# Gate arithmetic in the head, the modulation rows spread by ScalarE's transfers, and all expert weights copied by VectorE

### What does this kernel compute?

```python
mod = (silu(c) @ wmod).reshape(4, 6, 1, 128)
sa, ca, ga, sb, cb, gb = (mod[:, n] for n in range(6))
ga = (2 * (ga >= 0) - 1) * maximum(abs(ga), 0.25)      # gates kept off zero
gb = (2 * (gb >= 0) - 1) * maximum(abs(gb), 0.25)
h = layernorm(x) * (1 + ca) + sa
q, k, v = h @ Wq.T + bq, h @ Wk.T + bk, h @ Wv.T + bv
x = x + ga * (softmax(q @ k.T) @ v)
h = layernorm(x) * (1 + cb) + sb
top_w, top_i = top_k(softmax(h @ w_router), 2)
y = sum over the two chosen experts e: top_w * (gelu(h @ w1[e] + b1[e]) @ w2[e] + b2[e])
out = x + gb * y
```

### What does the change do?

The gate arithmetic moves from attention step 1 to the head of VectorE's program. ScalarE, not GpSimd, writes the modulation rows, after its eviction in round 5 of the head, and issues the broadcast read after step 0. The w1 copy in DRAM and its transfers go; VectorE copies w1 for all tiles: tiles 0 to 2 in attention steps 29 to 31, tile t + 2 in tile t after that. The register loaded for a copy also serves the bias addition of that tile.

```diff
-W1_DMA, W1_BUF = 16, 7
+FETCH_STEP = {NT - 3: 0, NT - 2: 1, NT - 1: 2}
...
 # SyncE
-            sp.wait_ge(s("w1_joined"), 1)
-            sp.dma_start(w1_dram.rearrange("(e p) h -> p e h", p=P), w1_sb[:]).then_inc(s("w1_written"), 16)
...
-            for t in range(W1_BUF):
-                load_w1(t)
...
-                if what == "tile" and 1 <= n and n + W1_BUF - 1 < W1_DMA:
-                    load_w1(n + W1_BUF - 1)
 # GpSimd
-            def spread_mods():
-
-                pool.wait_ge(s("mod_row_ready"), 1)
-                nc.gpsimd.dma_start(mod_dram, mod_r.rearrange("p j f -> p (j f)")).then_inc(s("mod_out"), 16)
-                pool.wait_ge(s("mod_out"), 16)
-                nc.gpsimd.dma_start(mod_b[:].rearrange("p b j f -> p (b j f)"), mod_dram.rearrange("(o b) f -> o (b f)", o=1)
-                                    .to_broadcast([P, B * 4 * D])).then_inc(s("mod_in"), 16)
...
                 if what == "attend":
                     attend(n)
-                    if n == 0:
-                        spread_mods()
 # ScalarE
             for n in range(8):
                 round_of(("P", 0, n))
+                if n == 5:
+                    act.wait_ge(s("mod_row_ready"), 1)
+                    act.dma_start(mod_dram, mod_r.rearrange("p j f -> p (j f)")).then_inc(s("mod_out"), 16)
             for what, n in ORDER:
                 if what == "attend":
                     attend(n)
+                    if n == 0:
+                        act.wait_ge(s("mod_out"), 16)
+                        act.dma_start(mod_b[:].rearrange("p b j f -> p (b j f)"), mod_dram.rearrange("(o b) f -> o (b f)", o=1)
+                                      .to_broadcast([P, B * 4 * D])).then_inc(s("mod_in"), 16)
...
-                    if t < W1_DMA:
-                        act.wait_ge(s(f"w1_in_{t % W1_BUF}"), 16 * (t // W1_BUF + 1))
-                    else:
-                        act.wait_ge(s("tile_weights"), t - W1_DMA + 1)
+                    act.wait_ge(s("tile_weights"), t + 1)
 # VectorE
             def attend(i):
...
-                if i == 1:
-                    clamp()
...
             def tile(t):

-                if W1_DMA <= t + 2 < ALL_TILES:
-                    if t + 2 == W1_DMA:
-                        dve.wait_ge(s("w1_joined"), 1)
+                if 3 <= t + 2 < ALL_TILES:
                     dve.wait_ge(s("gelu_ready"), t)
                     fetch(t + 2)
...
-                    if t - 1 not in expert:
-                        expert[t - 1] = load_expert(dve, t - 1)
...
             dve.wait_ge(s("blank_ready"), 1)
+
+            gates = mod_r[:, 0:4:3]
+            dve.wait_ge(s("mod_row_taken"), 1)
+            nc.vector.tensor_scalar(mod_r[:, 2], mod_r[:, 2], 1.0, None, ALU.add)
+            link(nc.vector.tensor_scalar(sgn_r, gates, 0.0, 2.0, ALU.is_ge, ALU.mult))
+            link(nc.vector.scalar_tensor_tensor(gates, gates, -1.0, gates, ALU.mult, ALU.max))
+            link(nc.vector.tensor_scalar(gates, gates, 0.25, None, ALU.max))
+            nc.vector.scalar_tensor_tensor(gates, sgn_r, -1.0, gates, ALU.add, ALU.mult).then_inc(s("mod_row_ready"), 1)
             for n in range(2, 8):
                 round_of(("P", 0, n))
             for what, n in ORDER:
                 if what == "attend":
                     attend(n)
+                    if n in FETCH_STEP:
+                        if n == NT - 3:
+                            dve.wait_ge(s("w1_joined"), 1)
+                        fetch(FETCH_STEP[n])
 # TensorE
-                    if t < W1_DMA:
-                        pe.wait_ge(s(f"w1_in_{t % W1_BUF}"), 16 * (t // W1_BUF + 1))
-                    else:
-                        pe.wait_ge(s("tile_weights"), t - W1_DMA + 1)
+                    pe.wait_ge(s("tile_weights"), t + 1)
```

More of the change, by code:

```diff
@@ L327, in build @@
         xT = sb("xT", [P, 3, P])
-        w1_early = qk[:, 0].rearrange("p a b -> p (a b)")[:, 0:W1_BUF * (HID + HB)].bitcast(F32).rearrange("p (n h) -> p n h", h=HID + HB)
-        def w1_of(t):
-            return w1_early[:, t % W1_BUF] if t < W1_DMA else w1_t[:, t % 3]
         blank_rows = h_parts[:].rearrange("p a b -> p (a b)")[:, 0:BLANK_ROWS * ROW].bitcast(F32)
@@ L346, in build @@
         slot_runs = slots_dram.rearrange("(n j) r -> n (j r)", j=BLANK_ROWS)
-        w1_dram = nc.dram_tensor("w1_biased", (E * P, HID + HB), F32, kind="Internal").ap()
         mod_dram = nc.dram_tensor("mods", (B, 4 * D), F32, kind="Internal").ap()
@@ L352, in build @@
             "ident_ready w_loaded x_first x_loaded c_loaded qkv_bias_loaded router_loaded wmod_loaded mod_row_mm mod_row_taken mod_row_ready mod_out mod_in "
-            "w1_loaded w1_joined w1_written w1_in_0 w1_in_1 w1_in_2 w1_in_3 w1_in_4 w1_in_5 w1_in_6 w2_loaded bias_loaded "
+            "w1_loaded w1_joined w2_loaded bias_loaded "
             "mod_mm mod_ready c_exp_ready c_silu_ready wT_mm wT_hi_ready wT_lo_ready "
@@ L429, in load_row @@
                 return sp.value_load(row_i[0:1, t:t + 1], min_val=0, max_val=NSLOT + (UNUSED - 1) * P)
[L431 to L439, removed]
             def load_tile(t):
@@ L730, in tile @@
                         ins = nc.scalar.activation(gT[:, t % 2, j * P:(j + 1) * P], ps_h(t)[:, j * P:(j + 1) * P],
-                                                   ACT.Gelu_apprx_tanh, bias=w1_of(t)[:, HID + j:HID + j + 1])
+                                                   ACT.Gelu_apprx_tanh, bias=w1_t[:, t % 3][:, HID + j:HID + j + 1])
                     ins.then_inc(s("gelu_ready"), 1)
@@ L1001, in choices @@
                         choose(g)
[L1003 to L1011, removed]
             def attend(i):
@@ L1341, in tile @@
                         pe.wait_ge(s("gelu_ready"), t - 1)
-                    if t < W1_DMA:
-                        pe.wait_ge(s(f"w1_in_{t % W1_BUF}"), 16 * (t // W1_BUF + 1))
-                    else:
-                        pe.wait_ge(s("tile_weights"), t - W1_DMA + 1)
+                    pe.wait_ge(s("tile_weights"), t + 1)
                     for j in range(HB):
-                        ins = nc.tensor.matmul(ps_h(t)[:, j * P:(j + 1) * P], w1_of(t)[:, j * P:(j + 1) * P], xT[:, t % 3],
+                        ins = nc.tensor.matmul(ps_h(t)[:, j * P:(j + 1) * P], w1_t[:, t % 3][:, j * P:(j + 1) * P], xT[:, t % 3],
                                                start=True, stop=True)
```

### What does the profiler show before the change?

The page is one execution under the profiler, slowest core; times in us unless marked ns, Lnnn a source line. Parts: engine busy times, 40 slices in busy tenths (PEclk is TensorE's granted clock), DMA queues, the critical chain, the costliest instruction groups (busy, mean ns, idle before and its releaser), DMA issues.

```text
span 344.8 us, 8731 instructions
## 1 busy us (share of the span) xinstructions
PE 316.1 (92%) x2488; PEld 298.1 (86%) x2488; DVE 247.2 (72%) x921; ACT 196.2 (57%) x516; POOL 164.0 (48%) x190
## 2 busy tenths in 40 slices
PE   6963999998999999999999999989999999999970
PEld 4852989996898988989999989889999999999960
DVE  5795478899799987899976757645444445679866
ACT  2532565445643556435455756666676767887870
POOL 6021200222004676127873677777777754455550
PEclk9998799999999999999999999999999999999995
DMA  6489600000600101201832276524333326475624
GB/s 193 127 229 337 170 2 0 2 2 3 245 2 9 41 23 56 62 11 54 245 97 64 55 205 163 155 73 139 98 91 90 85 76 181 147 207 157 196 78 130
DMA packets 41039, 37.06 MB, mean 107 GB/s; under 512 B 9245, under 2 KB 33181, under 8 KB 40865
## 3 DMA queue, kind: packets, MB, share of 16 engines
q1 hardware_dynamic: 35264, 25.66, 27.9%
q0 software_dynamic: 4672, 10.58, 9.0%
q10 hardware_dynamic: 1056, 0.26, 0.3%
HBM read 21.69 MB, written 14.26 MB: 104 GB/s over the span
## 4 chain that ended last, share of the span: by engine, by line
PE 65%; DVE 21%; DMA 5%; issue 4%; DVEq 2%; ACT 1%; SPq 1%; POOL 0%
PE ps_t L1364 15%; PE ps_s L1347 15%; PE ps_o L1274 12%; PE ps_t L1288 6%; DVE nmax L1016 3%; PE ps_s L1182 3%; PE ps_s L1184 3%; PE ps_s L1183 3%; PE ps_s L1331 2%; DVEq L392 2%; DMA mods<-pT 2%; DVE h_f L827 2%; DVE h L787 1%; PE ps_m L1239 1%; DMA pT<-in_L_wmod_dram 1%
## 5 line engine op out<-in xcount | busy, mean ns | idle before, releaser
L601 POOL DMA_INDIRECT pairs<-pT,dst_i x71 | 70.5, 993 | 39.8 <-DVE pT L1121 29.4
L730 ACT ACTIVATE probs<-ps_s,w_t 128x128 f32<-128x128 f32 x220 | 63.0, 369 | 28.3 <-DVE w_t L1091 16.9
L580 POOL DMA_INDIRECT slots<-h,slot_i x64 | 62.5, 977 | 34.6 <-issue 17.7
L1364 PE MATMUL ps_t<-w_sb,probs 128*128 x568 | 75.7, 276 | 2.2 <-DVE pT L1121 1.7
L1364 PEld LDWEIGHTS ps_t<-w_sb,probs 128*128 128x128 f32 x568 | 69.1, 192 | 3.4 <-issue 3.4
L1274 PE MATMUL ps_o<-v_sb,pT 128*128 128x128 f32 x512 | 64.1, 280 | 1.7 <-DVE x_sb L872 1.7
L1274 PEld LDWEIGHTS ps_o<-v_sb,pT 128*128 128x128 f32 x512 | 62.2, 196 | 3.7 <-DVE x_sb L872 2.5
L694 ACT ACTIVATE probs<-ps_s,nmax 128x1024 f32<-128x1024 f32 x32 | 35.6, 1112 | 41.4 <-DVE nmax L1016 41.4
L1347 PE MATMUL ps_s<-xT,w_t 128*128 128x128 f32 x440 | 58.2, 275 | 0.2 <-DVE w_t L1091 0.2
L1347 PEld LDWEIGHTS ps_s<-xT,w_t 128*128 128x128 f32 x440 | 53.5, 192 | 0.4 <-issue 0.3
L554 POOL TENSOR_TENSOR rstd<-var,mhalf 128x4 f32<-128x4 f32 x16 | 16.5, 1036 | 75.4 <-DVE var L781 66.5
(11 more groups left out here) (195 smaller groups left out, 448.1 us busy)
## 6 DMA issues: line engine op xcount, KB each, us to landing
xs<-slots SPq DMA_DIRECT2D x71, 65.0 KB
qk<-w_biased SPq DMA_DIRECT2D x16, 258.0 KB, 4.0
pT<-pairs SPq DMA_DIRECT2D x7, 512.0 KB, 4.1
w_biased<-w_sb SPq DMA_DIRECT2D x1, 2064.0 KB, 7.1
w_sb<-in_L_ffn_w_dram SPq DMA_DIRECT2D x1, 2048.0 KB, 15.7
out_dram<-x_sb SPq DMA_DIRECT2D x7, 256.0 KB
x_sb<-in_L_attn_x_dram SPq DMA_DIRECT2D x3, 512.0 KB, 3.8
pairs<-pT,dst_i POOLq DMA_INDIRECT x71
```

What stands on the lines that cost most here:

```text
L580: nc.gpsimd.indirect_dma_start(out=slots_dram, out_offset=bass.IndirectOffsetOnAxis(ap=slot_i[:, k, first + t:first + t + 1], axis=0), in_ ...
L601: nc.gpsimd.indirect_dma_start(out=y_dram, out_offset=bass.IndirectOffsetOnAxis(ap=dst_i[:, u, 0:1], axis=0), in_=y_sb[:, u], in_offset=No ...
L730: ins = nc.scalar.activation(gT[:, t % 2, j * P:(j + 1) * P], ps_h(t)[:, j * P:(j + 1) * P], ACT.Gelu_apprx_tanh, bias=w1_of(t)[:, HID + j ...
L1364: ins = nc.tensor.matmul(ps_y(t - 1), gT[:, (t - 1) % 2, j * P:(j + 1) * P], w[:, bass.ds(at + j * D, D)], start=(j == 0), stop=(j == HB - 1))
```

### How fast was the old version?

| what | value |
|---|---|
| median of 3 runs | 346.27 us (345.13 to 346.9) |
| the profiled execution's own time | 346.58 us |
| its span | 344.8 us |
| TensorE busy | 316.1 us (92%) |
| VectorE busy | 247.2 us (72%) |
| ScalarE busy | 196.2 us (57%) |
| GpSimd busy | 164.0 us (48%) |
| TensorE busy from 30 to 35 us, granted clock | 1.09 us, 0.76 |
| TensorE from 35 to 40 us, granted clock | 5.00 us, 0.55 |
| TensorE from 200 to 230 us | 28.2 of 30 us |
| VectorE from 200 to 230 us | 18.5 of 30 us |
| gate arithmetic on VectorE (L1007 to L1011) | 22.64 to 24.25 us |
| VectorE idle in the head before 14.47 us | 1.16 us |

### What was predicted before the run?

It took GpSimd's wait to bound early attention and VectorE's chain the first sixteen expert tiles, with TensorE 94% busy. Sum: 346.3 - 6 (stall) + 0.5 (attention copies) + 4 (tile copies) = 344.8 us, between 341 and 349.

### Faster or slower?

The edit saved 2.4% of the run time.

| what | before | after |
|---|---|---|
| median | 346.30 us (345.13 to 346.90, 4 runs) | 337.83 us (337.74 to 337.88, 4 runs) |
| profiled execution, its span | 346.58, 344.8 us | 337.86, 336.1 us |
| scores of step 0, step 4 read (L1016, now L974) | 18.97, 41.29 us | 19.03, 33.04 us |
| TensorE from 200 to 230 us | 28.2 us busy | 28.7 us busy |
| VectorE from 200 to 230 us | 18.5 us busy | 21.4 us busy |

The ratio is 0.9759, 95% interval 0.9733 to 0.9785: faster by 8.5 us, outside the predicted range of 341 to 349.

What follows compares the result with a forecast made beforehand.

Steps and rivals of the forecast that it cites:

- both places where the change acts: Early attention, predicted to gain 6 us, and the first sixteen expert tiles with the last attention steps, predicted to lose 4.5.
- the stall that goes: Early attention: GpSimd stands still 4.99 us until its DRAM write lands; VectorE idles 4.21 us, TensorE behind it.
- I put the gain at 5 to 7 us, 6 in the middle: Attention steps 1 to 4: gate arithmetic in the head and ScalarE's write save 6 us; all later attention moves up.
- The wait for [the broadcast's] landing should shrink too: Early attention: the broadcast goes out some 8 us sooner, shortening the wait for its landing; no separate size given.
- Each copy adds 0.4 to 0.6 us, 6.5 us for thirteen: First sixteen expert tiles: VectorE copies cost 6.5 us; about 2.4 us of its waiting absorbs part, leaving 4.
- the three copies in attention: Last attention steps: three w1 copies on VectorE cost about 0.5 us together.
- No wait of TensorE ends with [the expert weights'] transfers, so I count nothing: Expert weights no longer written and read through DRAM: transfers are freed, but the gain is counted as nothing.
- The way to the other side: Broadcast queues behind 4 MB of weights, halving the gain; thirteen copies count in full: 350 us; chance of slower 0.23.

### Why was the prediction wrong?

The prediction expected 344.8 us and the kernel took 337.83. It named both places where the change acts and the stall that goes. It missed two terms, both towards slower: the copies, which it charged 4.5 us and which cost nothing on balance, and the stall, which it took for 6 us and which was worth 7.2 us by the medians and 8.25 in the traces.

- **The main cause.** The kernel got faster because the modulation rows are written and spread early enough that nobody waits for them. With this part alone the kernel took 338.37 us beside 345.61, 7.2 of the 8.5 us; with the copies alone it took 345.56. In the traces of the kernels before and after the lead is 8.25 us at attention step 4 and 8.71 at the last expert addition. The time came from three things: 1.4 us of gate arithmetic out of step 1, 4.2 us of waiting for GpSimd, and 2.6 us of TensorE running at the lower clock behind the stall; the last is as long as that only in the one trace of the kernel before.
- **"I put the gain at 5 to 7 us, 6 in the middle", for the stall of attention steps 1 to 4: undersized.** It held the arithmetic and the wait, which are 5.6 us together in the trace, and left out the clock, though the profile showed TensorE at 0.55 from 35 to 40 us. When the kernel before was given 46 transposes of no use to keep TensorE busy during the stall, and the stall was left in place, the clock stayed at 1.00 and step 4 came 4.88 us behind step 3 instead of 7.52. The trace of before overstates this piece: another execution with the same stall needed 6.19, and the transposes gained 1.4 us by the medians. The Trainium skill, "TensorE: Matmul & The Clock Gate", Part 1, says that the gated clock is the default, that activity releases it, and that how many matmuls run slow differs from run to run. The traces agree: the granted clock was 0.50 behind the stall, for 4 us in one execution and from 34 us to between 36 and 38 in another.
- **"The wait for [the broadcast's] landing should shrink too": right, and it was needed.** When only GpSimd's wait was moved, behind the power of the variance that VectorE stood waiting for, VectorE waited 6.34 us for the broadcast and the kernel took 344.83 us beside 345.61. The early write is what removes both waits. Whether the engine that issues it matters is open in part: with GpSimd writing early in ScalarE's place the kernel took 340.73 us beside 346.07, 2.4 us more than the 338.37 with ScalarE issuing. Two traces, one with each engine, whose first scores are both read at 21.3 us instead of 19.0, agree within 0.1 us in the attention steps, so the difference lies in front of them; what lengthened that part was not found.
- **"Each copy adds 0.4 to 0.6 us, 6.5 us for thirteen", of which 4 us were to stay on the path, with 0.5 us more for the three copies in attention: this is the step that failed.** With the copies alone the kernel took 345.56 us beside 345.61, a ratio of 0.9971 to 1.0027, where this step asks for about 350. The step did see that one of two register reads falls away, but it mis-sized the copy and left the way back at nothing.
  - The size: in the kernel before, two additions without a copy between them were 0.77 us apart, 0.48 of it idle time for the read. With a copy and its read in place of that read they are 0.90 apart: the copy starts before the addition in front of it has ended, and only 0.12 us of idle time (0.27 in a later pair, also 0.90 apart) are left behind it. That is 0.13 us for such a pair, and more where a read stands in front of other work. The three copies in attention cost 0.8 us of the lead, and together with them it fell by 1.9 us up to tile 12, from 8.25 to 6.31, and not by 4.5.
  - The way back: at tiles 13 to 15 the kernel before already had a copy and two reads to a tile, and the changed kernel has one read less. There the lead grew by 1.3, 0.6 and 1.0 us, to 9.27, and settled at 8.60 where TensorE sets the pace again. The sum held no term for this.
  - The balance is 0.35 us of gain in this pair of traces, too little for the medians to show.
- **How much hung on sharing the read.** With a read of its own put back in front of the first sixteen additions the changed kernel took 347.51 us, 9.7 us more and slower than before. So copies that do not share the read cost about 8.7 us (347.51 beside 346.07, in spite of the 7.2 us that the early spread gains), more than the prediction feared, and eat the whole gain of the early spread. The same two additions were then 1.54 us apart: a copy costs 0.13 us of the path where its read replaces another, and 0.77 us where both reads stay. Of this, the busy time of VectorE shows only the 0.43 us of the copy.
- **"No wait of TensorE ends with [the expert weights'] transfers, so I count nothing": nothing speaks against it.** In the trace of the kernel before, no idle time of TensorE from 186 to 236 us, the first sixteen tiles and some behind them, ends with a transfer. The kernel without these transfers, and with the spread as before, took 345.56 us beside 345.61, and its lead stayed within 1.63 to 1.70 us from attention step 5 to step 29. No run took the transfers out without putting copies in, so a small gain by them, hidden in the 0.35 us above, is not excluded.
- **The way to the other side** (the broadcast queued behind 4 MB of weights, thirteen copies in full, 350 us) did not come about in either half. The broadcast did take longer to land, 9.6 us instead of 7.8, but it was issued 10 us sooner and was there when VectorE came to it at 30.01 us.

### What carries over to other kernels?

A stall of TensorE can cost more than its length, because the work behind it may run at the lower clock (here 1.4 us by the medians, behind 5.5 us of idle time); read the granted clock in the windows behind a stall and add that to the gain. When a change adds instructions on a busy engine, count its sequencer's register reads before and after as well as its busy time: here one read put back cost 0.61 us and a copy is 0.43 us of busy time, and sharing the read decided the sign. And follow a transfer chain to its end before moving one wait of it, as the next landing may end at the same place.

### What was not expected of the hardware?

A read of one number from SBUF into a VectorE register costs 0.61 us of the path when the additions behind it are what everything waits for. In the trace of the kernel with the reads put back, the views of the line that reads them, with count, shortest, median and longest duration in ns:

```profile
L384 DVEq TENSOR_LOAD <-tile_i x87: 298/306/1041, 167.1 to 327.1; - x87
L384 DVEq FUSED_REGOPS  x87: 190/190/213, 167.6 to 327.7; - x87
```

The load is 0.306 us and the register arithmetic behind it 0.190. What else makes up the 0.61 us was not taken apart; short sequencer instructions and gaps stand between them. A read that falls beside a running copy shows less: in most places of the changed kernel 0.26 to 0.33 us of idle time are left in front of the next instruction. The Trainium skill, "DMA: Bandwidth & Descriptors", "Latency and other measured facts", gives `tensor_load` a floor of about 600 ns; here the load itself is recorded with half of that, 0.306 us, and only the whole sequence comes to it.

The head, the part in front of attention step 0, has two lengths. In five executions of the kernel with the early spread alone four took 338.31 to 338.37 us and one 340.61. In the traces the late head starts with a short delay of the first weights: TensorE idles 0.63 us in front of its first real transposes instead of 0.40, the matmuls that follow then take longer (the 4x512 modulation product 1.87 us instead of 1.02), and everything is 2.3 us later by the first scores. The product in the changed kernel, which has the early head, and in the kernel with the early spread alone:

```profile
7.37 1.02 PE L1169 MATMUL ps_t<-pT,c_silu 128*4 128x512 f32 x2
8.24 1.87 PE L1198 MATMUL ps_t<-pT,c_silu 128*4 128x512 f32 x2
```

With GpSimd writing early all four executions took 340.68 to 340.79 us, and the trace of one has the late head too. The granted clock reads 1.00 in both kinds, so its records do not explain it; no run was made to find the cause.
